# An attention and FFN layer: columns and smaller projection weights loaded first, the gate by Silu, all head and query sums on TensorE, lists laid out anew

## The chip, the cores and the metric

One Trainium2 chip, 8 cores, each running the same program on its own 1/8 of the tokens, with all of the weights. The metric is device time in microseconds of the slowest core. No data passes between the cores. TensorE is called PE here, its weight loads PEld, VectorE DVE, ScalarE ACT, GpSimd POOL, and SyncE, which only issues transfers, SP.

## What is computed

```python
x = x + _layernorm(_L0_attn_ref(_layernorm(x), ...))      # x: 16 x 512 tokens, 128 features
x = x + _layernorm(_L0_ffn_ref(_layernorm(x), ...))

# attention, 16 heads of 8, within one token
xn = _rms(x, g1); Q, K, V = xn @ Wq.T, xn @ Wk.T, xn @ Wv.T
pQ, pK = elu(Q), elu(K); Q1, Q2 = split(pQ); K1, K2 = split(pK)
kv1 = einsum('bshe,bshd->bsed', K1, V) * SCALE            # sums over the 16 heads
kv2 = einsum('bshe,bshd->bsed', K2, V) * SCALE
w1 = einsum('bshe,bsed->bshd', Q1, kv1); w2 = einsum('bshe,bsed->bshd', Q2, kv2)
attn = (1.0 - LAMBDA_INIT) * _rms(w1 - lmb * w2, g2); attn = _rms(attn, g3) + attn
out = gelu(attn @ W1.T) @ W2.T + attn
# FFN, ternary weights, hidden width 512
h = silu(x @ w1.T * s1) * (x @ w2.T * s2)
h = gelu(h @ h1.T * sh1); h = gelu(h @ h2.T * sh2); return h @ w3.T * s3
```

## The kernel before

Each core has 1024 tokens: 8 tiles of 128, worked on in 4 pairs (`PAIR = 2`). The program gives every engine one list of steps, written out by hand as a row of calls at the end of its block; an engine goes through its list in order, and a step that waits for a semaphore holds up all that stands behind it. PSUM has 8 banks, and the table `BANK_USES` says which results follow each other in each bank; `wait_bank_read` makes PE wait until the result before has been read.

A tile goes through these steps. The names are those of the helpers in the code.

- **Head.** SP issues the load of Wq, Wk, Wv and W1 as one tensor (L385), then the columns (per-feature scales and g1, L386), half of x, and the other weights; ACT issues the first two pairs of x (L498). `keep_clock` has PE multiply the identity by itself until there is work. `centre_projections` (L889) multiplies the projection weights by `gained_centre` (L688, which needs the columns), so that the first layer norm's mean and g1 are within them, and ACT copies the result in three pieces to `wqkv_centred` (L515). `transpose_x` and `copy_x_t` bring x to feature-major form, `qkv` (L902) computes the projections, and ACT copies them, scaled by 1/std (L526).
- **Attention.** ACT and DVE compute elu (L534, L537, L745). `kv_products` (L294) forms all products K·V of a tile, 1024 per token, on DVE or POOL; `kv_sums` (L913) adds up the heads on PE, as 16 matmuls of the identity for a pair. `w_products` (L330) and `w_sums` (L928) do the same for the queries, with 8 matmuls for a tile; for the tiles in `W_HALVED`, DVE or POOL first add one half of the products to the other (`w_halves`, L313), and PE has 4 matmuls left. Each of these fp32 matmuls is two rows in the trace. Then come the norm of the heads and of the token (ACT, DVE, POOL), `transpose_attn_3`, `mlp_up` (L949), `mlp_gelu` (L584), `mlp_down` (L962, L963), the layer norm (`block_squares` on ACT, `rstd` on POOL, `block_residual` on DVE), the next one (`mid_squares`, `rstd`, `normalise_mid`, L809), and `transpose_xn2` (L882).
- **FFN.** Activations are split in a high part (fp32r) and the rest, `high` and `low`, so that each product is two fast matmuls. `gate_chunk` (L984) has 8 matmuls for one of 4 chunks of a pair. ACT computes `tanh` of half the first sum (L640), DVE makes silu of it (`silu`, L822) and multiplies by the second (`gate`, L828). `hidden_start` and `hidden_chunk` are the layers h1 and h2 (L1003, L1005), 8 matmuls a chunk, with `gelu` (L657) on ACT. `down` (L1021) is the last product. Last come a layer norm, the residual (`final`, L843) and the store.

ACT holds one table of functions at a time; `load_table` (L546) changes it. Exp and Ln are in one table, Gelu and Tanh in another.

The order of the steps of each engine is what the change touches most. For PE it begins:

```python
keep_clock(10); transpose_x(0); centre_projections(); transpose_x(1); keep_clock(2); qkv(0); qkv(1)
transpose_x(2); transpose_x(3); qkv(2); qkv(3); qkv(4); qkv(5); qkv(6); qkv(7); keep_clock(1); kv_sums(0)
kv_sums(1); w_sums(1); w_sums(0); kv_sums(2); w_sums(2); transpose_attn_3(0); w_sums(3); mlp_up(0)
```

## Time and profile before

| what | us |
| --- | --- |
| median of 3 runs (102.08 to 102.2) | 102.11 |
| the profiled execution's own time | 102.09 |
| its span, by the page (slowest core 99.8; all cores 99.6 to 100.0) | 99.8 |
| what lies around the span | 2.3 |
| PE busy | 92.2 |
| ACT busy | 68.5 |
| DVE busy | 65.3 |
| POOL busy | 42.4 |

The span is the time from the first to the last instruction of the core that the page shows. Busy times are sums over an engine's instructions; matmuls overlap, so that a busy PE says only that some matmul was on its way. "PEld" is the load of a matmul's weights, which overlaps the matmul before it. A name in a row is that of the tensor; `x_t` also stands for the MLP's hidden activations, `w_sb` for W2 and W3, and `h_act` for the outputs of both h1 and h2.

### The profile page before, as it was taken

Reading aid. Unit: us, or ns where it says so; the run is one execution under the profiler, and the core shown is the slowest. Engines: PE = TensorE matmul, PEld = TensorE weight load, DVE = VectorE, ACT = ScalarE, POOL = GpSimd, SP = SyncE. Lnnn points to the kernel's source line nnn. Section 1 sums busy time; section 2 is a strip of 40 time slices with the busy share of each in tenths; the row PEclk is TensorE's granted clock in tenths of the full one; section 3 lists DMA queues with packets and bytes.
Section 4 is the critical chain, followed back from the end, with each engine's and each line's share of the span. In section 5 each row is a group of like instructions: output and inputs, shape, how many; then the busy total and the mean of one; then the engine's idle time right before and its main releaser. Section 6 shows DMA issues by size and latency. Waiting matters only on the chain.

```text
span 99.8 us, 2031 instructions; the slowest of 8 cores (99.6 to 100.0 us)
## 1 busy us (share of the span) xinstructions
PE 92.2 (92%) x716; PEld 86.1 (86%) x716; DVE 65.3 (65%) x164; ACT 68.5 (69%) x191; POOL 42.4 (43%) x76
## 2 busy tenths in 40 slices
PE   3998989999998999799989999999999999999940
PEld 3985649999997899599689799999999999999930
DVE  0077399999699956999983699686889126220201
ACT  3105999960395878899999998787682673534690
POOL 5066300199637955537545468706220281302000
PEclk9999999999999999999999999999999999999998
DMA  2889998996000000000000000000000001010101
GB/s 47 199 130 233 377 300 217 425 412 250 23 7 0 7 0 0 0 0 0 0 7 3 0 0 0 0 7 0 0 0 7 7 0 53 0 53 0 56 10 53
DMA packets 3884, 7.18 MB, mean 72 GB/s; under 512 B 416, under 2 KB 2080, under 8 KB 3616
## 3 DMA queue, kind: packets, MB, share of 16 engines
q1 hardware_dynamic: 3440, 6.70, 21.4%
q10 hardware_dynamic: 432, 0.33, 1.6%
q8 instruction: 7, 0.11, 0.5%
q14 instruction: 5, 0.04, 0.1%
HBM read 3.88 MB, written 0.52 MB: 44 GB/s over the span
## 4 chain that ended last, share of the span: by engine, by line
PE 63%; ACT 17%; DVE 11%; POOL 3%; issue 3%; DVEq 0%; POOLq 0%; ACTq 0%
PE ps L1003 15%; PE ps L1005 15%; PE ps L913 7%; PE ps L984 6%; PE ps L1021 5%; PE ps L878 5%; PE ps L928 4%; ACT L546 4%; DVE kv_prods L294 2%; PE ps L882 2%; PE ps L902 2%; ACT token_factor L573 2%; POOL rstd_attn L448 1%; DVE qkv_sb L745 1%; ACT attn_u L563 1%
## 5 line engine op out<-in xcount | busy, mean ns | idle before, releaser
L657 ACT ACTIVATE h_act<-ps,columns_sb 128x256 f32<-128x256 f32 x32 | 14.9, 474 | 8.6 <-PE ps L1005 8.5
L1003 PE MATMUL ps<-gate_act_hi,h_hi 128*128 128x256 f32 x64 | 16.1, 287 | 0.0
L1003 PE MATMUL ps<-h_act_hi,h_hi 128*128 128x256 f32 x64 | 16.0, 286 | 0.0
L1005 PE MATMUL ps<-gate_act_lo,h_hi 128*128 128x256 f32 x64 | 15.6, 280 | 0.0
L1005 PE MATMUL ps<-h_act_lo,h_hi 128*128 128x256 f32 x64 | 15.6, 280 | 0.0
L913 PE MATMUL ps<-kv_prods,ident 128*128 128x128 f32 x128 | 14.9, 276 | 0.2 <-DVE kv_prods L294 0.2
L913 PEld LDWEIGHTS ps<-kv_prods,ident 128*128 128x128 f32 x128 | 14.5, 192 | 0.3 <-ACT qkv_sb L526 0.3
L1003 PEld LDWEIGHTS ps<-gate_act_hi,h_hi 128*128 128x128 f32 x64 | 12.0, 188 | 0.4 <-issue 0.3
L1003 PEld LDWEIGHTS ps<-h_act_hi,h_hi 128*128 128x128 f32 x64 | 12.1, 188 | 0.2 <-issue 0.2
L1005 PEld LDWEIGHTS ps<-h_act_lo,h_hi 128*128 128x128 f32 x64 | 12.1, 188 | 0.0
L1005 PEld LDWEIGHTS ps<-gate_act_lo,h_hi 128*128 128x128 f32 x64 | 12.1, 188 | 0.0
L928 PE MATMUL ps<-w_prods,ident 128*128 128x128 f32 x88 | 10.8, 277 | 0.3 <-DVE w_prods L313 0.3
L928 PEld LDWEIGHTS ps<-w_prods,ident 128*128 128x128 f32 x88 | 10.2, 192 | 0.5 <-DVE w_prods L313 0.5
L294 POOL TENSOR_TENSOR kv_prods<-qkv_sb 128x1024 f32<-128x1024 f32 x3 | 6.2, 2078 | 10.1 <-DVE qkv_sb L745 10.1
L546 ACT ACT_TABLE_LOAD x7 | 9.0, 1283 | 1.8 <-PEq L1107 1.7
L330 DVE TENSOR_TENSOR w_prods<-qkv_sb,ps 128x1024 f32<-128x1024 f32 x8 | 9.6, 1216 | 0.1
L843 DVE SCALAR_TENSOR_TENSOR x<-ps,rstd_ffn,x 128x128 f32<-128x128 f32 x8 | 2.4, 345 | 10.5 <-POOL rstd_ffn L448 6.5
L367 POOL TENSOR_TENSOR gate_act_lo<-gate_act,gate_act_hi 128x256 fp32r<-128x256 f32 x8 | 5.9, 759 | 7.4 <-DVE gate_act_hi L833 7.4
L984 PE MATMUL ps<-xn_hi,f_hi 128*128 128x256 f32 x32 | 8.4, 296 | 0.0
L1021 PE MATMUL ps<-w_centred,h_act 128*128 128x128 f32 x64 | 8.3, 275 | 0.0
L833 DVE CAST h_act_hi<-h_act 128x256 fp32r<-128x256 f32 x10 | 3.7, 375 | 6.5 <-ACT h_act L657 6.5
L984 PE MATMUL ps<-xn_lo,f_hi 128*128 128x256 f32 x32 | 7.9, 280 | 0.0
(114 smaller groups left out, 209.0 us busy)
## 6 DMA issues: line engine op xcount, KB each, us to landing
h_full<-in_h_t SPq DMA_DIRECT2D x2, 1024.0 KB, 13.8
h_hi<-h_full SPq DMA_DIRECT2D x2, 1024.0 KB, 7.8
f_full<-in_f_t SPq DMA_DIRECT2D x1, 512.0 KB, 9.7
f_hi<-f_full SPq DMA_DIRECT2D x1, 512.0 KB, 8.3
out<-x SPq DMA_DIRECT2D x3, 128.0 KB, 2.1
w_sb<-in_w SPq DMA_DIRECT2D x1, 320.0 KB, 8.9
wqk_sb<-in_wqk SPq DMA_DIRECT2D x1, 256.0 KB, 3.5
xs<-in_x ACTq DMA_DIRECT2D x2, 128.0 KB, 4.2
```

Of the source, the lines that this page charges most:

```text
L294: compute.tensor_tensor(kv_prods[:, t % KV_RING, :].rearrange("p (h e d) -> p h e d", d=HD, e=HD), k_ap, v_ap, ALU.mult).then_inc(kv_prods ...
L330: compute.tensor_tensor(w_prods[:, t % W_RING, :].rearrange("p (e h d) -> p e h d", e=HD, h=H), q_ap, kv_ap, ALU.mult).then_inc(w_prods_re ...
L367: compute.tensor_tensor(act_lo[name][:, p % 2, j, :], act_full[name][:, p % 2, j, :], act_hi[name][:, p % 2, j, :].bitcast(f32), ALU.subtr ...
L546: nc.scalar.preload_act_table_set(functions)
L657: nc.scalar.activation(act_full[name][:, p % 2, j, :], bank(name, p, j)[:, 0:PTOK], ACT.Gelu, scale=scale[:, j:j + 1]).then_inc(full_ready ...
L878: nc.tensor.matmul(ps[:, BANKS - 1, 0:PT], ident[:, :], ident[:, :], start=True, stop=True)
L913: last = nc.tensor.matmul(kv_bank(p), ident[:, :], parts[:, :, h, :], start=(h == 0), stop=(h == heads_left - 1))
L928: last = nc.tensor.matmul(tile_of(bank("attn", t // PAIR), t), ident[:, :], parts[:, e, :], start=(e == 0), stop=(e == parts_left - 1))
L984: last = nc.tensor.matmul(to, weight, tokens, start=(part is xn2_hi), stop=(part is xn2_lo))
L1003: nc.tensor.matmul(to, w_hi[what][:, w_at], act_hi[source][:, p % 2, k, :], start=(k == 0), stop=False)
L1005: last = nc.tensor.matmul(to, w_hi[what][:, w_at], act_lo[source][:, p % 2, k, :], start=False, stop=(k == NC - 1))
L1021: last = nc.tensor.matmul(to, act_full["h2"][:, p % 2, k, token], w23_centred[:, 1 + k, :], start=(k == 0), stop=(k == NC - 1))
```

## The change

- **Loads.** The columns are now SP's first transfer. Wq, Wk and Wv (192 KB) are loaded without W1 (64 KB), which SP issues only after pair 1 of x has landed; all other weights stand behind that wait. All of x, and the rows, are issued by ACT.
- **Start.** PE's fillers multiply a tile of zeros, which DVE writes as its first instruction, instead of the identity from POOL. There are 8 ahead of the centring matmul, which now comes ahead of the first transposes. DVE, no longer ACT, copies the three pieces of the projections, behind the statistics of pairs 0 and 1; ACT copies x_t of pairs 0 and 2.
- **Gate.** ACT computes Silu of the first sum (scale `f1_scale`), and DVE has one multiply left for a chunk: 16 instructions of L822 go. POOL's two instructions that made the halved scales go too. Silu is in a table of its own, so that ACT has 9 table loads instead of 7.
- **Sums.** `TILES_ON_PE` lists all 8 tiles, so that the new code for sums on DVE isn't used; `W_HALVED` goes from 5 tiles (0, 3, 5, 6, 7) to 6 (2 to 7). kv_products on POOL are those of tiles 5 and 4 (before: 4, 6, 7).
- **Memory.** `attn_u` now lies in the memory of `x1`, and W1 has a tensor of its own.
- **Lists.** All engines' lists, the table of the banks, and which engine takes a step are laid out anew; a norm's root is split in two steps, and some steps of a pair into steps of a tile.

```diff
-    W_HALVED = (0, 3, 5, 6, 7,)
+    TILES_ON_PE = (0, 1, 2, 3, 4, 5, 6, 7)
+    W_HALVED = (2, 3, 4, 5, 6, 7,)
...
-            sp.dma_start(wqk1_sb[:, :], wqk1).then_inc(wqk1_loaded, 16)
             sp.dma_start(columns_sb[:, :], columns).then_inc(columns_loaded, 16)
-            sp.dma_start(xs[:, PAIR * 2:, :], x_v[:, PAIR * 2:, :]).then_inc(x_loaded[2], 16)
-            sp.dma_start(rows_sb[:, :], rows.partition_broadcast(PT)).then_inc(rows_loaded, 16)
+            sp.dma_start(wqkv[:, :], wqk1[:, 0:3 * E]).then_inc(wqkv_loaded, 16)
+            sp.wait_ge(x_loaded[1], 16)
+            sp.dma_start(w1[:, :], wqk1[:, 3 * E:]).then_inc(w1_loaded, 16)
             sp.dma_start(w23_sb[:, :, :], w23.rearrange("(k p) o -> p k o", p=PT)).then_inc(w23_loaded, 16)
...
-            def tanh(p, j):
+            def silu(p, j):
...
-                nc.scalar.activation(act_full["gate"][:, p % 2, j, :], bank("gate", p, j)[:, 0:PTOK], ACT.Tanh,
-                                     scale=half_f1_scale[:, j:j + 1]).then_inc(tanh_ready, 1)
+                nc.scalar.activation(act_full["gate"][:, p % 2, j, :], bank("gate", p, j)[:, 0:PTOK], ACT.Silu,
+                                     scale=f1_scale[:, j:j + 1]).then_inc(silu_ready, 1)
...
+            def zeros_of():
+                nc.vector.memset(zeros[:, :], 0.0).then_inc(zeros_ready, 1)
...
-            def silu(p, j):
-                dve.wait_ge(tanh_ready, NC * p + j + 1)
-                chunk = act_full["gate"][:, p % 2, j, :]
-                nc.vector.scalar_tensor_tensor(chunk, chunk, 1.0, bank("gate", p, j)[:, 0:PTOK], ALU.add, ALU.mult
-                                               ).then_inc(silu_ready, 1)
-
             def gate(p, j):
...
-                nc.vector.scalar_tensor_tensor(chunk, bank("gate", p, j)[:, PTOK:], gate_scale[:, j:j + 1], chunk,
+                nc.vector.scalar_tensor_tensor(chunk, bank("gate", p, j)[:, PTOK:], f2_scale[:, j:j + 1], chunk,
...
-            pe.wait_ge(ident_ready, 1)
+            pe.wait_ge(zeros_ready, 1)
...
-            keep_clock(10); transpose_x(0); centre_projections(); transpose_x(1); keep_clock(2); qkv(0); qkv(1)
...
+            keep_clock(8); centre_projections(); transpose_x(0); transpose_x(1); qkv(0); qkv(1); transpose_x(2)
...
+            w_sums(0); w_sums(1); w_sums(2); w_sums(3); kv_sums(2); transpose_attn_3(0); total_rests(); keep_clock(1)
+            mlp_up(0); keep_clock(6); transpose_attn_3(1); mlp_down(0); mlp_up(1); w_sums(5); mlp_down(1); w_sums(4)
+            kv_sums(3); transpose_xn2(0)
```

How the instructions move. First, DVE from its start to the first elu, before (L688 is `gained_centre`, L735 and L739 are the statistics, L716 `copy_x_t`, L745 elu):

```order
L688 TENSOR_SCALAR gained_centre<-centre,columns_sb 128x128
L735 BN_STATS in_parts<-xs 128x6 x2
L739 BN_AGGR in_stats<-in_parts 128x2 x2
L735 BN_STATS in_parts<-xs 128x6 x2
L739 BN_AGGR in_stats<-in_parts 128x2 x2
L716 COPY x_t<-ps 128x256 x2
```

and with the change, where L800 and L804 are the statistics and L754 the copy of the projections:

```order
L744 MEMSET zeros 128x128
L750 TENSOR_SCALAR gained_centre<-centre,columns_sb 128x128
L800 BN_STATS in_parts<-xs 128x6 x2
L804 BN_AGGR in_stats<-in_parts 128x2 x2
L800 BN_STATS in_parts<-xs 128x6 x2
L804 BN_AGGR in_stats<-in_parts 128x2 x2
L754 TENSOR_SCALAR wqkv_centred<-ps 128x16x8
L754 TENSOR_SCALAR wqkv_centred<-ps 128x8x16 x2
```

The copy of the projections has come to DVE, behind the statistics of pair 1, which wait for that pair's x; the copy of pair 0's x_t has gone to ACT.

Second, PE from `w_sums` of the first tiles on, before:

```order
L928 MATMUL ps<-w_prods,ident 128x128 x12
L913 MATMUL ps<-kv_prods,ident 128x128 x16
L928 MATMUL ps<-w_prods,ident 128x128 x8
L882 MATMUL ps<-ident,attn 128x128 x2
L928 MATMUL ps<-w_prods,ident 128x128 x4
L949 MATMUL ps<-attn_3t,wqk_sb 128x256
```

and with the change (L995 is `w_sums`, L980 `kv_sums`, L948 the transposes, L944 fillers, L1017 `mlp_up`, L1030 and L1031 `mlp_down`):

```order
L995 MATMUL ps<-w_prods,ident 128x128 x24
L980 MATMUL ps<-kv_prods,ident 128x128 x16
L948 MATMUL ps<-ident,attn 128x128 x2
L1004 MATMUL ps<-rest_sums,ones_col 1x1 x3
L944 MATMUL ps<-zeros 128x128
L1017 MATMUL ps<-attn_3t,w 128x256
L944 MATMUL ps<-zeros 128x128 x6
L948 MATMUL ps<-ident,attn 128x128 x2
L1030 MATMUL ps<-centre,attn_3t 128x128
L1031 MATMUL ps<-w_centred,x_t 128x128
```

All sums of tiles 0 to 3 now stand ahead of `kv_sums(2)`, six fillers stand ahead of the second `transpose_attn_3`, and the sums of tiles 4 and 5 come behind it.

Third, DVE between the norm of the first heads and `block_residual(0)`, before:

```order
L793 SCALAR_TENSOR_TENSOR attn<-token_factor,rstd_tok,attn 128x128 x2
L745 SCALAR_TENSOR_TENSOR qkv_sb<-exp_part,qkv_sb 128x2x256
L313 TENSOR_TENSOR w_prods<-w_prods 128x512
L725 COPY attn_3t<-ps 128x256
L330 TENSOR_TENSOR w_prods<-qkv_sb,ps 128x1024 x2
```

and with the change (L862 is the end of pair 0's norm, L387 that of pair 1, `tokens(1)`):

```order
L862 SCALAR_TENSOR_TENSOR attn<-token_factor,rstd_tok,attn 128x128 x2
L795 TENSOR_REDUCE w_sum<-w_sb 128x5
L364 TENSOR_TENSOR w_prods<-qkv_sb,ps 128x1024 x2
L387 TENSOR_TENSOR attn<-attn,token_factor 128x256
L338 TENSOR_TENSOR w_prods<-w_prods 128x512
L319 TENSOR_TENSOR kv_prods<-qkv_sb 128x1024
L338 TENSOR_TENSOR w_prods<-w_prods 128x512
L821 TENSOR_SCALAR has_rests<-ps 1x1
L319 TENSOR_TENSOR kv_prods<-qkv_sb 128x1024
```

What PE's second `transpose_attn_3` waits for, L387, now stands behind a reduction of the weights and two `w_products`.

## Rows read from the trace of the kernel before

**Rows 1.** The page: busy times, DMA in 40 slices, the chain's shares by engine

```profile
PE 92.2 (92%) x716; PEld 86.1 (86%) x716; DVE 65.3 (65%) x164; ACT 68.5 (69%) x191; POOL 42.4 (43%) x76
...
DMA  2889998996000000000000000000000001010101
...
PE 63%; ACT 17%; DVE 11%; POOL 3%; issue 3%; DVEq 0%; POOLq 0%; ACTq 0%
```

**Rows 2.** Windows, slowest core: busy us (instructions), granted clock, DMA share, GB/s

```profile
30.00:42.50 12.50, 11.53 (x98) 10.38 (x97) 10.37 (x23) 9.69 (x32) 8.17 (x11) 1.00 0.01 1
42.50:60.00 17.50, 17.05 (x132) 15.64 (x131) 14.34 (x40) 17.30 (x57) 9.15 (x17) 1.00 0.00 1
60.00:94.40 34.40, 34.40 (x297) 34.39 (x296) 19.28 (x56) 21.09 (x65) 11.74 (x19) 1.00 0.03 10
```

**Rows 3.** The chain in order of time: start us, us, what

```profile
1.51 4.64 PE ps L878 x20
...
6.58 1.09 PE ps L889 x2
...
7.88 0.67 ACT wqkv_centred L515 x2
8.64 1.54 PE ps L902 x4
...
12.87 2.37 DVE kv_prods L294 x2
15.24 0.14 issue
15.38 7.38 PE ps L913 x64
22.76 2.73 PE ps L928 x24
```

**Rows 4.** Timeline of DVE in the head, with [idle before <-releaser]

```profile
4.91 0.29 DVE L688 TENSOR_SCALAR gained_centre<-centre,columns_sb 128x128 f32<-128x128 f32 x1 [4.91 <-DMA columns_sb<-in_columns]
...
6.84 0.48 DVE L735 BATCH_NORM_STATS2 in_parts<-xs 128x6 f32<-128x128 f32 x2 [0.97 <-DMA xs<-in_x]
7.36 0.25 DVE L739 BATCH_NORM_AGGREGATE in_stats<-in_parts 128x2 f32<-128x6 f32 x2
```

**Rows 5.** Core 3: its span, and its first kv_sums from its timeline

```profile
core 3: 99.6 us, clock 1.000
...
14.91 1.35 PE L913 MATMUL ps<-kv_prods,ident 128*128 128x128 f32 x10 [0.16 <-DVE kv_prods L294]
```

**Rows 6.** Groups by line, shapes apart: xcount | busy us, mean ns | idle before

```profile
L546 ACT ACT_TABLE_LOAD x7 | 9.0, 1283 | 1.8 <-PEq L1107 1.7
L822 DVE SCALAR_TENSOR_TENSOR gate_act<-gate_act,ps 128x256 f32<-128x256 f32 x16 | 6.5, 414 | 1.5 <-ACT gate_act L640 1.5
L294 DVE TENSOR_TENSOR kv_prods<-qkv_sb 128x1024 f32<-128x1024 f32 x5 | 6.0, 1219 | 0.0
L330 DVE TENSOR_TENSOR w_prods<-qkv_sb,ps 128x1024 f32<-128x1024 f32 x8 | 9.6, 1216 | 0.1
L313 DVE TENSOR_TENSOR w_prods<-w_prods 128x512 f32<-128x512 f32 x3 | 2.4, 805 | 0.0
L730 DVE TENSOR_REDUCE w_sum<-w_sb 128x5 f32<-128x640 f32 x1 | 0.8, 814 | 0.0
```

**Rows 7.** Timeline of PE in the middle

```profile
40.67 0.38 PE L882 MATMUL ps<-ident,attn 128*128 128x128 f32 x2
...
42.52 0.43 PE L984 MATMUL ps<-xn_hi,f_hi 128*128 128x256 f32 x1
```

**Rows 8.** The chain in order of time: the norm of pair 0, and the end

```profile
29.42 0.61 DVE attn L793 x2
...
94.36 0.47 ACT h_act L657
94.85 1.28 ACT L546
```

369 lines of the change are left out of this document (207 added, 162 removed), and 6 rows, old and new, of the table BANK_USES.

## The prediction

> **What bounds the kernel now.** I read the page first. PE is busy for 92.2 of 99.8 us, and the chain of waits is PE for 63% [rows 1], so PE is the bound on average; the windows say where it isn't. From 60 to 94.4 PE has no idle time at all, from 42.5 to 60 it has 0.45, from 30 to 42.5 one us [rows 2]. The reader is to see that there are three stretches: a head of 15.4 us, in which PE mostly waits or runs fillers, 79 us in which it is nearly full, and a tail of 5.4 us after the last h2 product at 94.36 (gelu, table load, norm, store) [rows 8]. The tail isn't changed. So only three things can move the end: when the head hands over, how many rows PE has to run, and how much it waits. DVE (65.3 us) and ACT (68.5) matter only where PE waits for them.
>
> The sum is made against the profiled execution's 102.09 us, of which 99.8 are the span; the median of the runs is 102.11, so nothing has to be shifted. 0.2% (0.2 us) is about what a measurement of this kernel can tell from no change.
>
> **The head.** Before, 20 rows of fillers held PE from 1.51 to 6.15, two transposes followed, and the centring product ran from 6.58 to 7.67; ACT's copies ended at 8.55, and qkv began at 8.64 [rows 3]. With the change 16 rows at 0.232 (4.64/20) are 3.7 us, from about 0.9, when DVE's zeros can be there, to 4.6. DVE's `gained_centre` waited until 4.91 for the columns [rows 4]; they now go first, so I keep 4.9 as the late bound. 0.29 for it, 1.09 for the product: 6.3 instead of 7.67. The copy is now on DVE behind the statistics of pair 1, and these waited for their x until 6.84 and ended at 7.61 [rows 4]. This is the doubtful step. The other weights are now held back until this x has landed, so I take 5.6 to 5.8 for it and 6.4 for the end of the statistics. No row shows the copy on DVE; the nearest is 0.29 for the same 128x128 in L688 [rows 4], three times 0.86, as on ACT. qkv then starts near 7.25, 1.4 earlier. From qkv to the first kv_sums the instructions are the same (6.74 us, 8.64 to 15.38 [rows 3]): **14.0 instead of 15.38, -1.4**. Bounds: -0.2 if x lands no earlier, -1.9 if it and the columns land one us sooner. That the head reaches the end one to one is seen on core 3: its kv_sums start at 14.91, 0.47 before the slowest core's, and its span is 99.6 [rows 5].
>
> What is late next is DVE. Ahead of the fourth `kv_products` now stand two lambda instructions, an elu and two `second_queries`; by the durations of the rows (1.2 for the products [rows 6]) DVE is done at 17.9 where PE is free at 17.7: **+0.3**.
>
> **PE's rows.** One more tile is halved: 4 matmuls fewer, 8 rows (88 to 80). 24 rows took 2.73 and 64 took 7.38 [rows 3], 0.115 each: **-0.9**. The price is DVE's one more L313, 0.8 [rows 6], which I carry in the next term. The same 64 gate products, 256 hidden products and 64 rows of down remain.
>
> **The middle.** Before, from 15.38 to the first gate product at 42.52 [rows 7], PE ran 128 rows of kv_sums and 72 of w_sums (23.0 us at 0.115) and some 2.5 us of transposes, MLP and flag: about 1.7 of 27.1 us were waits or fillers. With the change: kv_sums(0) to 17.7, (1) from 18.0 to 21.7, w_sums of four tiles (48 rows, 5.5) to 27.2, kv_sums(2) to 30.9. DVE meanwhile does four w_products and two halvings, and is done by 25.3, in time. The heads' norm of pair 0 then ends at about 30.3 (before 30.03 [rows 8]); transposes, flag and `mlp_up(0)` take PE to 32.0. Now PE waits: `transpose_attn_3(1)` needs `tokens(1)`, which on DVE stands behind the reduction of the weights (0.8) and two w_products (1.2 each) [rows 6]: 30.3 + 0.8 + 2.4 + 0.4 is 33.95. The six fillers (12 rows, 1.4 us) stand in that gap and cost nothing while it is there; were tokens(1) early, they themselves would be the cost. From 33.95 PE is full: MLP of pairs 0 and 1, two halved tiles and kv_sums(3), 8.0 us to 42.0. Then it waits for the low part of pair 0, behind `mid_squares(1)`, an added table load (1.28 [rows 6]), the root of the heads of pair 2 and `xn2_high` on ACT: about 43.5 for the first gate product. That is 1.0 later than before, but with `mlp_down(1)` and `transpose_xn2(1)` done (1.1), and 0.9 of PE's rows saved. In waits and fillers PE has about 3.6 us from 14.0 to 43.5 against 1.7 before: +1.9, of which 0.3 is counted above: **+1.6**. Bounds: 0 (all of it is caught up) to +2.6 (each of the two waits half a us longer).
>
> What the Trainium skill says on this: its page "ScalarE: Activation LUTs", under "Table sets: the hidden batching unit", gives about 2.7 us for a table load, and the loads here take 1283 ns [rows 6], so the trace disagrees. By the page's figure the added load alone would push the first gate product back by another 1.4 us; by the row it doesn't.
>
> **The FFN.** DVE loses 16 instructions of 414 ns, 6.6 us [rows 6], POOL two small ones. I cost that at nothing: PE has no idle time from 60 to 94.4 [rows 2], so no wait there is for DVE to give back. ACT gets the second added load, 2.6 us in all for both, on top of 17.3 busy of 17.5 us from 42.5 to 60 [rows 2]; that is where a new wait would be. Going through the lists with the durations above I find PE waits of 0.3 to 0.5 us at the third and fourth `transpose_attn_3`, at h1(1, 1) and at `transpose_xn2(2)`, 1.6 together; the 51.8 us from 42.52 to 94.36 before hold some 2.2 us beyond the rows' own pace. With small handovers that such a count leaves out, I take **-0.1**. Bounds: -1.2 to +1.5. In the second half Silu's and Gelu's loads are a gate phase of two pairs apart, with 24 hidden products queued on PE, which cover them.
>
> **The loads.** w23 and the FFN's weights are issued some 3 us later. The DMA engines are at 8 to 9 tenths from 2.5 us on anyway [rows 1], so I take them to arrive at most one us later, and ACT's sums over them (the flag) have slack until `total_rests`. Cost nothing; up to +0.5 if they hold up ACT ahead of `squares(0)`.
>
> **Sum.** -1.4 + 0.3 - 0.9 + 1.6 - 0.1 = -0.5 us: 102.09 - 0.5 = **101.6 us**.
>
> **The rivals.**
> - **The lists fit better than my count** (24%). Each handover is known to 0.2 us only, and a wait of PE can vanish where DVE, 6.6 us lighter, is ahead. Then the middle costs 0.8 and the FFN gives back 0.8: -1.4 + 0.3 - 0.9 + 0.8 - 0.8 = -2.0, 100.1 to 100.8. Against it: DVE isn't lighter before the first gate product.
> - **The copy of the projections waits for x** (16%), the case that ends slower. If pair 1 lands at 6.84 as before, the statistics end at 7.61 and DVE's copy at 8.5; the head's gain is 0.2 instead of 1.4, and the sum is +0.7: 102.8. It decides from a landing of 6.3 on: then the sum is 0. For it speaks that ACT's queue now has two more transfers that share the engines; against it, that five later ones wait.
> - **PE's waits in the middle and in the FFN grow with ACT's two loads** (14%), +1.5 on the FFN's term or +1 on the middle's: 102.6 to 103.2.
> - **The clock** (4%). The first fillers ran at 0.232 a row and the kv_sums at 0.115, which are the levels of 1.2 and 2.4 GHz [rows 3]. Should PE's 2 to 3 idle us around 32 drop it, the following rows take twice as long, and at the start it ran at the low level for over 4 us: some 2 us lost, 103.6. From 30 to 42.5, with one us of idle time before, the granted clock was 1.00 [rows 2]. The Trainium skill, "TensorE: Matmul & The Clock Gate", Part 1, has an idle array go back to 1.2 GHz; by that rule the result would be this case.
> - **The change does nothing that counts** (7%): gains and waits cancel, within 0.2 us of 102.1.
>
> **How the numbers follow.** My forecast, -0.1 to -1.0, has 35%. Faster by over 0.2%: 0.33 of it, 0.24 of the first rival and a little of the others, 0.57. Slower: 0.16, 0.14 and 0.04 less what overlaps no change, 0.31. The rest, 0.12, is within 0.2%. The range reaches to the first rival's 100.4 and to 103.0, and leaves out the clock and the outer bounds.
>
> **What the profile of the changed kernel would show.** Right: the first kv_sums at 14.0 (wrong over 14.6); DVE's copies of the projections near 6.4; w_sums with 80 rows; an idle stretch of PE of half a us or more ahead of the second `transpose_attn_3` at 34, with tokens(1) as its releaser; the first gate product near 43.5; the last h2 product at 93.8; nine table loads of 1283 ns; DVE's busy time some 6 us lower. Wrong: copies at 7.6 (second rival), rows of kv_sums(3) at 0.23 (the clock), PE idle for over 2 us behind 44 (third rival), or for under 1 (first rival).

## The result, and the profile after

The changed kernel takes **103.03 us** (102.91 to 103.36, 4 runs) against 102.09 for the kernel before (101.76 to 102.20) on the same chip: 1.0102 times as long, interval 1.0069 to 1.0136. The forecast was 101.6, range 100.4 to 103.0. The profiled execution took 102.91 us, its slowest core, 3, spans 101.1.

The page of after, in the lines that answer to [rows 1]: busy times, the DMA engines in 40 slices, the chain's shares.

```profile
PE 92.7 (92%) x714; PEld 86.5 (86%) x714; DVE 64.0 (63%) x159; ACT 70.3 (70%) x190; POOL 35.3 (35%) x68
...
DMA  1754999995000000000000000000000100010012
...
PE 65%; ACT 12%; DVE 8%; DMA 5%; issue 4%; POOL 2%; SPq 0%; DVEq 0%; ACTq 0%
```

DMA is new in the chain. The chain in order of time (start, length, what) says which transfer:

```profile
1.16 5.25 DMA wqkv<-in_wqk
6.46 1.66 PE ps L955 x2
8.14 0.84 DVE wqkv_centred L754 x3
...
16.38 7.40 PE ps L980 x64
...
45.76 3.15 PE ps L1052 x24
...
95.82 1.28 ACT L602
```

The landing of the projections (5.25 us) has taken the place of the fillers of [rows 3] as the head's first link, and the first kv_sums (L980) start at 16.38 instead of 15.38. PE's timeline of the same core shows two losses at once: idle time in brackets, and rows at half the pace behind it.

```profile
1.04 3.79 PE L944 MATMUL ps<-zeros 128*128 128x128 f32 x16 [1.04 <-DVE zeros L744]
6.46 1.65 PE L955 MATMUL ps<-wqkv,gained_centre 128*128 128x384 f32 x2 [1.63 <-DMA wqkv<-in_wqk]
...
9.10 2.07 PE L969 MATMUL ps<-wqkv_centred,x_t 128*128 128x384 f32 x4
...
16.38 7.38 PE L980 MATMUL ps<-kv_prods,ident 128*128 128x128 f32 x64
```

On the slowest core of before, 1, the same view has the centring product at 1.28 and the first qkv at 1.53:

```profile
6.37 1.28 PE L889 MATMUL ps<-wqk_sb,gained_centre 128*128 128x384 f32 x2
```

So the product starts 0.09 later than before (6.46 against 6.37): what the early columns were to bring is gone. The slow rows then add 0.37 and 0.54, which makes the 1.0.

On core 4 of after the low clock is in the granted clock too (column before the last two, a share of full speed: 0.50 from 9 to 11, which is 1.2 GHz); on core 3 that column reads 1.00 beside rows at half pace, so in the head I go by the rows.

```profile
7.00:9.00 2.00, 1.46 (x6) 0.95 (x5) 1.93 (x12) 0.38 (x1) 1.15 (x3) 0.70 0.54 19
9.00:11.00 2.00, 2.00 (x5) 0.98 (x5) 0.53 (x3) 0.71 (x2) 1.54 (x3) 0.50 0.65 157
```

The fillers show that the two cores came to their slow rows in different ways. Each view gives the shortest, median and longest of the 16 filler rows in ns, core 3 first, then core 4 with its product and qkv:

```profile
L944 PE MATMUL ps<-zeros x16: 421/421/579, 1.0 to 4.4; 128*128 128x128 f32 x16
...
L944 PE MATMUL ps<-zeros x16: 274/421/582, 1.0 to 4.4; 128*128 128x128 f32 x16
...
6.05 0.91 PE L955 MATMUL ps<-wqkv,gained_centre 128*128 128x384 f32 x2 [1.39 <-DMA wqkv<-in_wqk]
...
7.94 2.90 PE L969 MATMUL ps<-wqkv_centred,x_t 128*128 128x384 f32 x4 [0.54 <-DVE wqkv_centred L754]
```

On core 3 no filler was faster than 421 ns, where such rows take 275 at the full clock. So the clock didn't fall in the gap there: it hadn't risen when the fillers ended. Cores 0, 2 and 5 are like it. On cores 4 and 6 it rose in the last two fillers, the product behind the gap was fast, and only qkv was slow.

DVE in the head (answers to [rows 4]): the columns are there at 2.8, pair 1 of x only at 6.66.

```profile
2.79 0.29 DVE L750 TENSOR_SCALAR gained_centre<-centre,columns_sb 128x128 f32<-128x128 f32 x1 [1.81 <-DMA columns_sb<-in_columns]
...
6.66 0.49 DVE L800 BATCH_NORM_STATS2 in_parts<-xs 128x6 f32<-128x128 f32 x2 [2.78 <-DMA xs<-in_x]
...
8.14 0.84 DVE L754 TENSOR_SCALAR wqkv_centred<-ps 128x128 f32<-128x128 f32 x3 [0.71 <-PE ps L955]
```

Behind the head nothing has changed in length: from the first kv_sums to the last table load 79.44 us (95.82 - 16.38) against 79.47 before (94.85 [rows 8] less 15.38 [rows 3]). This holds on all cores. For every run below I read two numbers from each of its 8 cores: when the **first kv_sums** start (the head), and the time from there to the last table load (the **body**).

| run | ratio to before | first kv_sums, 8 cores | body, 8 cores |
| --- | --- | --- | --- |
| before | 1 | 14.78 to 15.38 | 79.44 to 79.59 |
| after | 1.0102 (1.0069 to 1.0136) | 14.89 to 16.38 | 79.31 to 79.66 |
| e_fillers | 1.0041 (1.0006 to 1.0077) | 14.30 to 15.46 | 79.27 to 79.50 |
| e_before_gap | 1.0195 (1.0132 to 1.0258) | 13.73 to 16.36 | 79.43 to 79.57 |
| e_no_mid_fill | 1.0298 (1.0263 to 1.0332) | 13.54 to 16.13 | 79.29 to 81.35 |
| e_lambda | 1.0128 (1.0085 to 1.0171) | 13.83 to 16.03 | 79.58 to 79.97 |
| e_fill_lam | 1.0104 (1.0034 to 1.0173) | 14.54 to 15.68 | 79.54 to 79.93 |
| e_fill_lam_act | 1.0047 (1.0004 to 1.0090) | 14.90 to 15.98 | 79.35 to 79.58 |
| e_no_hold | 1.0189 (1.0146 to 1.0232) | 16.09 to 17.85 | 79.37 to 79.69 |
| e_x2_on_sp | 1.0133 (1.0085 to 1.0182) | 13.40 to 17.37 | 79.50 to 79.94 |
| e_old_head | 1.0070 (1.0031 to 1.0108) | 14.76 to 16.03 | 79.44 to 79.74 |
| e_old_order | 1.0078 (1.0040 to 1.0115) | 13.97 to 15.20 | 79.41 to 79.85 |
| e_hold_x2 | 1.0182 (1.0130 to 1.0234) | 14.33 to 18.12 | 79.51 to 80.14 |
| e_hold_x0 | 1.0152 (1.0091 to 1.0213) | 14.37 to 15.25 | 79.54 to 79.79 |
| e_before_loads | 1.0018 (0.9997 to 1.0038) | 14.74 to 17.13 | 79.42 to 79.58 |
| e_before_loads12 | 1.0047 (1.0029 to 1.0065) | 14.62 to 15.88 | 79.44 to 79.61 |
| e_w2_whole | 1.0130 (1.0098 to 1.0162) | 14.24 to 16.29 | 79.64 to 79.80 |
| e_combo | 1.0147 (1.0071 to 1.0224) | 14.21 to 15.64 | 79.54 to 79.96 |
| e_tanh | 1.0658 (1.0579 to 1.0737) | 13.53 to 18.01 | 84.89 to 85.15 |
| e_before_silu | 1.2230 (1.2196 to 1.2264) | 14.43 to 15.35 | 100.24 to 101.78 |

One caution on the ratios: in some executions the last store of single cores landed some 2 us late (last section), which adds to them; the two right columns are free of it. Those columns come from one profiled execution of each run, and the landings differ from one execution to the next, so a few tenths between the slowest cores of two runs show little. The ratios rest on fast executions alone, while the profiled ones of e_before_gap, e_old_head, e_old_order, e_hold_x2, e_before_loads and e_tanh were slow ones, over 1.5% above the fastest of their kernel.

### The profile page after: what moved, and what is told of

Same layout as the page of the kernel before. It is cut to its first block, busy times and chain, and to the rows that moved or that the text cites. A ratio compares the mean times of both kernels' runs of the same rounds, so it can differ in the third digit from the quotient of the medians.

```text
span 101.1 us, 2022 instructions; the slowest of 8 cores (99.5 to 101.1 us)
## 1 busy us (share of the span) xinstructions
PE 92.7 (92%) x714; PEld 86.5 (86%) x714; DVE 64.0 (63%) x159; ACT 70.3 (70%) x190; POOL 35.3 (35%) x68
## 3 DMA queue, kind: packets, MB, share of 16 engines
q1 hardware_dynamic: 3296, 6.30, 17.9%
## 4 chain that ended last, share of the span: by engine, by line
PE 65%; ACT 12%; DVE 8%; DMA 5%; issue 4%; POOL 2%; SPq 0%; DVEq 0%; ACTq 0%
PE ps L1071 15%; PE ps L1073 15%; PE ps L1052 8%; PE ps L980 7%; PE ps L1089 5%; DMA wqkv<-in_wqk 5%; ACT L602 4%; PE ps L995 4%; PE ps L969 3%; PE ps L1030 2%; PE ps L1031 2%; PE ps L955 2%; PE ps L1017 1%; DVE w_prods L364 1%; DVE w_prods L338 1%
## 5 line engine op out<-in xcount | busy, mean ns | idle before, releaser
L716 ACT ACTIVATE h_act<-ps,columns_sb 128x256 f32<-128x256 f32 x32 | 14.2, 475 | 6.2 <-PE ps L1073 5.9
L1071 PE MATMUL ps<-h_act_hi,h_hi 128*128 128x256 f32 x64 | 16.1, 289 | 0.0
L1073 PE MATMUL ps<-gate_act_lo,h_hi 128*128 128x256 f32 x64 | 15.4, 281 | 0.0
L980 PEld LDWEIGHTS ps<-kv_prods,ident 128*128 128x128 f32 x128 | 14.5, 192 | 0.6 <-issue 0.6
L980 PE MATMUL ps<-kv_prods,ident 128*128 128x128 f32 x128 | 14.9, 276 | 0.0
L602 ACT ACT_TABLE_LOAD x9 | 11.5, 1283 | 2.8 <-issue 2.6
L995 PE MATMUL ps<-w_prods,ident 128*128 128x128 f32 x80 | 9.7, 275 | 0.0
L995 PEld LDWEIGHTS ps<-w_prods,ident 128*128 128x128 f32 x80 | 9.4, 192 | 0.1
L1089 PEld LDWEIGHTS ps<-w_centred,h_act 128*128 128x128 f32 x64 | 7.7, 192 | 0.0
L944 PE MATMUL ps<-zeros 128*128 128x128 f32 x34 | 6.4, 351 | 1.0 <-DVE zeros L744 1.0
L890 DVE SCALAR_TENSOR_TENSOR gate_act<-ps,columns_sb,gate_act 128x256 f32<-128x256 f32 x16 | 7.2, 476 | 0.1
```

What stands on the lines that cost most here:

```text
L602: nc.scalar.preload_act_table_set(functions)
L716: nc.scalar.activation(act_full[name][:, p % 2, j, :], bank(name, p, j)[:, 0:PTOK], ACT.Gelu, scale=scale[:, j:j + 1]).then_inc(full_ready ...
L890: nc.vector.scalar_tensor_tensor(chunk, bank("gate", p, j)[:, PTOK:], f2_scale[:, j:j + 1], chunk, ALU.mult, ALU.mult).then_inc(full_ready ...
L944: nc.tensor.matmul(ps[:, BANKS - 1, 0:PT], zeros[:, :], zeros[:, :], start=True, stop=True)
L980: last = nc.tensor.matmul(kv_bank(p), ident[:, :], parts[:, :, h, :], start=(h == 0), stop=(h == heads_left - 1))
L995: last = nc.tensor.matmul(tile_of(bank("attn", t // PAIR), t), ident[:, :], parts[:, e, :], start=(e == 0), stop=(e == parts_left - 1))
```

## The experiments

### The clock of PE in its gaps

**e_fillers**, the changed kernel with more fillers:

```diff
-            keep_clock(8); centre_projections(); transpose_x(0); transpose_x(1); qkv(0); qkv(1); transpose_x(2)
+            keep_clock(14); centre_projections(); transpose_x(0); transpose_x(1); keep_clock(3); qkv(0); qkv(1); transpose_x(2)
```

> The changed kernel with 14 fillers ahead of the centring product instead of 8, and 3 more ahead of qkv(0). Theory A (the head lost the time because PE stood idle until wqkv landed near 6 us and then ran slow rows): the centring product goes from 1.65 to 0.9 us and qkv(0), qkv(1) from 2.1 to 2.9 down to 1.5; the first kv_sums come 0.7 to 1.4 us earlier, near 15.2, and the time is 102.0 to 102.4 (changed kernel 103.0). Rival B (PE's pace in the head is hidden by DVE's statistics or by the rows' landing): first kv_sums stay near 16.2, time within 0.2 of 103.0. Rival C (the middle and the FFN lost it): the same, no change.

The centring product is back at 0.81 to 0.91 and qkv at 1.53 on every core; core 3, PE:

```profile
1.04 4.89 PE L944 MATMUL ps<-zeros 128*128 128x128 f32 x28 [1.04 <-DVE zeros L744]
5.77 0.81 PE L955 MATMUL ps<-wqkv,gained_centre 128*128 128x384 f32 x2
...
7.56 1.53 PE L969 MATMUL ps<-wqkv_centred,x_t 128*128 128x384 f32 x4
```

The slowest first kv_sums come 0.92 earlier (15.46, core 5), although that core's projections landed later (6.75) than those of core 3 in after (6.41): it is the pace of the rows that was mended. By the ratios 0.6% of the 1.0% are gone, and the two intervals just touch.

**e_before_gap**, the counter-test: the kernel before, with `keep_clock(6)` in place of its first `keep_clock(10)`.

> The kernel before with 6 fillers instead of 10 ahead of the first transposes, so that PE's fillers end near 4.3 and PE stands for about 1.8 us until x and the columns are there; nothing else changed. Theory A (an idle PE in the head runs its next rows at the low clock): the centring product takes 1.6 instead of 0.9 to 1.1 us and the first qkv products 2 to 2.9 instead of 1.53 on some cores; kv_sums on the slowest core 0.5 to 1.5 us later than in before, the time the same amount longer. Rival (the low clock in the changed kernel has another cause, such as the zeros that the fillers multiply): rows as in before, no difference in time.

Core 0, PE: the fillers end early, 0.71 idle, and the same two products are slow that are slow in after.

```profile
1.52 2.93 PE L878 MATMUL ps<-ident 128*128 128x128 f32 x12 [1.52 <-POOL ident L409]
5.15 0.69 PE L882 MATMUL ps<-ident,xs 128*128 128x128 f32 x2 [0.71 <-DMA xs<-in_x]
6.05 1.62 PE L889 MATMUL ps<-wqk_sb,gained_centre 128*128 128x384 f32 x2 [0.21 <-DVE gained_centre L688]
...
8.74 2.24 PE L902 MATMUL ps<-wqkv_centred,x_t 128*128 128x384 f32 x4
```

Five cores have the product at 1.62, and the slowest kv_sums come at 16.36, as in after. Four fillers fewer alone bring about what the change suffered from. These fillers multiply the identity, so the zeros aren't the cause, the rival. On the five slow cores all 12 filler rows took 421 ns or more: here too the clock hadn't risen when they ended. Of the 20 rows of before, on its core 1, all took 421 or more as well, but PE went on without a gap, and the second row of its product was already faster (0.64 us for 384 columns, against 0.85 in the slow cores here).

**e_no_mid_fill**, the changed kernel without the six fillers ahead of the second `transpose_attn_3`.

> The changed kernel without the six fillers ahead of the second transpose of attention, so that PE stands for about 1.8 us at 34. By the prediction the fillers cost nothing: no gain without them. Theory F (no effect on the clock either): from the first kv_sums to the table load at the end 79.5 within 0.2. Rival (the clock falls in the gap, as in the head): rows of w_sums and kv_sums behind 35.7 at 0.23 each for some us, and 80.5 or more.

The rival holds, on five of eight cores: their body is 80.93 to 81.35, the other three have 79.29 to 79.31. Windows of core 0, then of core 4 (busy us and instructions of PE, PEld, DVE, ACT, POOL; granted clock; DMA), then two rows of core 0:

```profile
34.00:38.00 4.00, 3.52 (x17) 3.16 (x18) 3.61 (x6) 2.06 (x8) 0.76 (x2) 0.68 0.02 4
38.00:42.00 4.00, 4.00 (x34) 4.00 (x34) 1.38 (x5) 1.77 (x9) 1.36 (x3) 0.89 0.00 0
...
34.00:38.00 4.00, 4.00 (x37) 3.95 (x36) 2.90 (x6) 1.67 (x10) 1.86 (x4) 1.00 0.02 4
```

```profile
34.23 0.41 PE L948 MATMUL ps<-ident,attn 128*128 128x128 f32 x2 [1.68 <-DVE attn L387]
...
37.06 1.91 PE L995 MATMUL ps<-w_prods,ident 128*128 128x128 f32 x8
```

Eight rows took 1.91, where they take 1.05 in after. Here the clock did fall: the granted clock of core 0 is 0.68 from 34 to 38, behind rows at the full clock. The fillers cost nothing, as the three fast bodies (79.29 to 79.31) are at most 0.02 below the shortest of after (79.31), and they hold the clock: without them a gap of 1.6 to 1.7 us costs 1.6 to 2.0 on most cores. The Trainium skill, "TensorE: Matmul & The Clock Gate", Part 1, has an idle array go back to 1.2 GHz; five cores here agree, and three kept their pace through the same gap.

### What DVE does between the projections and the first products

**e_lambda** moves `lambda_products()` and `lambda_sum()` on DVE behind the first two `kv_products`, and `lambda_exp()` on ACT behind `elu_exp(1)`:

```diff
-            statistics_in(3); copy_x_t(1); lambda_products(); copy_x_t(3); elu(0); kv_products(0); kv_products(1)
-            lambda_sum(); elu(1); second_queries(0)
+            statistics_in(3); copy_x_t(1); copy_x_t(3); elu(0); kv_products(0); kv_products(1); lambda_products()
+            elu(1); lambda_sum(); second_queries(0)
```

> The changed kernel with lambda_products behind kv_products(1) on DVE and lambda_exp behind elu_exp(1) on ACT. In the profile of the change core 1 had its wqkv early, but DVE stood 2.9 us at lambda_products until the rows landed at 11.2. Theory: this is a second wait of the head, which shows only on cores whose wqkv comes early; the slowest core (16.38) had its rows in time, so the median moves by 0 to -0.3 us, and no core's DVE waits for rows ahead of elu(0). Rival: the rows are what most cores wait for, -0.5 us or more.

It aims at this row of core 1 in after, on which DVE stood for the rows tensor while PE waited for its first products:

```profile
11.26 0.16 DVE L761 TENSOR_TENSOR lam_work<-rows_sb 128x2 f32<-128x2 f32 x1 [2.92 <-DMA rows_sb<-in_rows]
```

Six cores now start at 13.83 to 14.74, but cores 0 and 2, whose qkv ran at the low clock, at 16.03 and 15.64. A wait was removed on cores that were early; the end is set by the late ones.

**e_fill_lam** has both edits.

> 14 fillers instead of 8 ahead of the centring product, 3 more ahead of qkv(0), and the lambda products and their Exp moved behind kv_products(1) and elu_exp(1). Theory A (the lost time is two things in the head: PE's rows at the low clock after its wait, and DVE standing at the lambda products for the rows tensor): with both mended the first kv_sums start at 14.0 to 14.9 on every core, and the load of the table at the end comes 79.3 to 79.7 us after it, so 101.4 to 101.9 us, at or below before. Rival (one of the two edits has no effect on the slowest core, which waits for the landing of the projections and of pair 1 of x): kv_sums at 15.3 or later on the slowest core and 102.6, as with the fillers alone.

The rival holds: no core is slow in its rows, and the slowest still starts at 15.68. On core 6 the fillers themselves are the bound; all but the last ran at the low clock, from 1.04 to 7.32 us, while the projections were there at 6.21. The same 28 rows took 4.89 in the row above and 6.28 here. Fillers are a bet on a landing: 16 rows are too few, 28 are sometimes too many.

**e_fill_lam_act** has, besides, the copy of the projections on ACT, as before.

> The same with the copy of the projections on ACT, ahead of copy_x_t(0), as in the kernel before. Theory B (DVE's copy waits for the statistics of pair 1, whose x lands at 6.1 to 6.9): the copy starts at the end of the centring product on each core, qkv starts 0 to 0.4 us earlier on the cores whose x is late, and the time is 0.1 to 0.4 us below that of the run with the copy on DVE. Rival (the centring product, which waits for the projections until 5.8 to 6.4, ends no earlier than the statistics, and ACT then has copy_x_t(0) behind the copy): no difference or 0.2 us more.

No gain in the head (14.90 to 15.98): ACT's `copy_x_t(0)` then stands behind the copy, and on core 0 qkv starts 0.36 after the copy's end (8.50, and 7.29 + 0.85), where with the copy on DVE it was 0.10 (7.81, and 6.87 + 0.84). The rival. The ratio is lower than that of e_fill_lam (1.0047 against 1.0104), but the intervals overlap, so the times don't decide.

### The loads

**e_no_hold** leaves out SP's `wait_ge(x_loaded[1], 16)`; **e_x2_on_sp** has SP issue the second half of x and the rows behind the projections, instead of ACT.

> The changed kernel without SP's wait for pair 1 of x: W1, w23 and the FFN's weights are issued at once behind wqkv. If holding them back bought time for wqkv and x, these now land later than 6.4 and 6.7 and the time goes up by 0.3 to 1.0 us. If the transfers ahead were bound by something else, wqkv and pair 1 land where they did (5.8 to 6.9) and the time is within 0.2 us of 103.0.

> The changed kernel with the second half of x and the rows issued by SP behind wqkv, as before the change, instead of by ACT. Theory A2 (wqkv, 192 KB, lands at 6 instead of 4.5 because ACT's queue, with x2 and rows on it, takes half of the DMA engines beside it): wqkv lands at 4.5 to 5.2, the centring product follows at once, the first kv_sums come 1 us earlier, time 101.9 to 102.3. Rival: all transfers are slow in the first 6 us whatever queue they are on: wqkv still lands at 5.8 to 6.4, time within 0.2 us of 103.0.

Without the wait the first kv_sums come at 16.1 to 17.9, and the lambda products, which need the rows, began at 9.8 to 14.2: the wait is worth about 1 us (1.0189 against 1.0102). With ACT's queue relieved the projections took 3.6 to 5.4 us to land, and the first kv_sums came at anything from 13.4 to 17.4: whose queue the other transfers stand in isn't the cause by itself.

What the columns' place costs is seen in the issue rows (kind, KB, us from issue to landing), first core 3 of after, then core 1 of before:

```profile
wqkv<-in_wqk SPq DMA_DIRECT2D x1, 192.0 KB, 5.3
...
wqk_sb<-in_wqk SPq DMA_DIRECT2D x1, 256.0 KB, 3.6
```

A smaller transfer took longer; it is now issued second, at 1.16, beside three of x and the rows. On seven cores of after it took 4.6 to 5.3 (3.1 on core 1), in before 3.5 to 4.8, from 0.4 earlier on. In the four profiled kernels that issue the projections first (32 cores) they took 3.1 to 5.1, in the median 4.0, and landed at 4.7; in the sixteen that issue them behind the columns (128 cores) 3.1 to 6.1, in the median 4.6, and landed at 5.8. The kernels differ in more than this, so that the place in the order is the cause isn't shown.

**e_hold_x2** (12 and 3 fillers, lambda late) has ACT wait for the projections before it issues the second half of x; **e_hold_x0** waits for pair 0 only, and SP holds the rest until the second half is there; it also has the edit of e_combo on ACT (below).

```diff
-            load_x(0); load_x(1); load_x(2); load_rows(); load_table(EXP_AND_LN); copy_x_t(0)
+            load_x(0); load_x(1); load_table(EXP_AND_LN); hold(); load_x(2); load_rows(); copy_x_t(0)
```

> 12 fillers ahead of the centring product, 3 ahead of qkv(0), the lambda products late, and ACT waits until the projections have landed before it issues the second half of x and the rows (256 and 134 KB), which shared the engines with the projections (192 KB) and pair 1 of x. Theory D (the head is bound by the bytes in flight ahead of the projections and of pair 1): the projections land at 4.3 to 5.0 instead of 5.0 to 6.5, pair 1 of x at 4.8 to 5.5, centring starts by 6.0, kv_sums by 14.2 on every core, and the time is 0.5 to 1.2 us below the same kernel without the wait. Rival D2 (the first landings take their 4 to 5 us whatever else is under way): they land as before; rival D3 (the second half of x, needed at 9.0 to 9.5 for its transposes and its statistics, lands at 9.5 or later and becomes the wait): kv_sums at 15 to 16.

> As e_combo with 12 fillers, and the loads held back in two steps: ACT issues the second half of x and the rows when pair 0 of x has landed (about 4), SP issues W1 and all that follows when the second half has landed. Theory D (bytes in flight set the landings): projections at 4.8 to 5.6, pair 1 at 4.8 to 6, the second half at 7.5 to 8.5, kv_sums at 13.9 to 14.6 on every core, 0.5 to 0.9 us below e_combo. Rival D3 (the second half lands at 9.5 or later): kv_sums at 15 to 17. Rival D4 (the weights, 3 us later, now hold up the sums over them on ACT): more than 79.8 from the first kv_sums to the load.

With the longer hold the second half landed up to 5.3 us after its issue, its statistics began as late as 11.15, and kv_sums at up to 18.12 (rival D3). With the shorter one the projections took 3.2 to 4.8 and kv_sums start at 14.37 to 15.25, seven cores by 14.71: theory D in part, 0.13 better than before on the slowest core of this execution. The time didn't follow: the ratio is 1.0152. In the profiled execution (102.72) the last store of core 4, which has the longest span, took 3.2 us; the last stores of the other executions aren't recorded.

**e_old_head** is the changed kernel with the head of before (loads, order, copy on ACT), with 12 and 2 fillers, the lambda products late and W1 as a transfer of its own; **e_old_order** the same with the new loads.

> The changed kernel with the head of before: projections, W1, columns, the second half of x and the rows in this order on SP with no wait, the first transposes ahead of the centring product, the copy on ACT, 12 fillers, the lambda products late. If all of the +1.0 us is in the head, the first kv_sums are back at 14.7 to 15.4 on the slowest core and the time is 101.8 to 102.3, no different from before. If some of it is in the lists behind the head, the time stays at 102.6 or more with kv_sums at 15.4.

> The loads as changed, but PE, ACT and DVE in the head in the order of before: 12 fillers, the first transposes ahead of the centring product, the copy of the projections on ACT, no copy_x_t(0) on ACT, the lambda products late. If the new order of the loads is what helps: kv_sums at 14.3 to 15.3, 0.3 to 0.7 earlier than in e_old_head, whose columns landed at 5.5 to 7.0. If the columns weren't the bound (the projections and x are): as in e_old_head, 14.8 to 16.0.

e_old_head came to 16.03, over its bound of 15.4, since there the columns, behind one more transfer, came late: `gained_centre` started at 5.4 to 7.0 (4.9 to 6.2 before). With the new loads the slowest core starts at 15.20: within these lists early columns brought the slowest first kv_sums forward by 0.8 in the two profiled executions. The times don't show it (1.0070 and 1.0078). The old order of the steps (15.20, with 12 and 2 fillers) came 0.5 ahead of the new one in e_fill_lam (15.68, with 14 and 3), but there the two fillers more were the bound, so that the order costs anything isn't shown.

**e_before_loads** takes the loads alone into the kernel before; **e_before_loads12** has two fillers more.

```diff
-            sp.dma_start(wqk1_sb[:, :], wqk1).then_inc(wqk1_loaded, 16)
             sp.dma_start(columns_sb[:, :], columns).then_inc(columns_loaded, 16)
-            sp.dma_start(xs[:, PAIR * 2:, :], x_v[:, PAIR * 2:, :]).then_inc(x_loaded[2], 16)
-            sp.dma_start(rows_sb[:, :], rows.partition_broadcast(PT)).then_inc(rows_loaded, 16)
+            sp.dma_start(wqkv, wqk1[:, 0:3 * E]).then_inc(wqk1_loaded, 16)
+            sp.wait_ge(x_loaded[1], 16)
+            sp.dma_start(w1, wqk1[:, 3 * E:]).then_inc(w1_loaded, 16)
```

> The kernel before with the changed order of the loads alone: columns, projections, the wait for pair 1 of x, W1 and the rest on SP; all of x and the rows on ACT. In the changed lists with the old order of the head this gave kv_sums at 14.0 to 15.2 against 14.8 to 16.0 with the old loads. Theory G (the early columns are worth 0.3 to 0.8 on the slowest core, as the projections' landing lets them): kv_sums at 14.0 to 15.1, and 101.3 to 101.9 us. Rival (10 fillers end before the projections land on some cores, whose first rows then run at the low clock; or the last store, late by some 2 us on single cores in the runs with other heads, takes it back): 102.3 to 103.5.

> The same with 12 fillers instead of 10. If the low clock is what is lost in e_before_loads, this one has qkv at 1.53 on every core and kv_sums at 14.2 to 15.2, 0.3 to 0.6 us faster than e_before_loads; if not, up to 0.3 us slower, since two more fillers stand ahead of the first transposes.

The median was 102.16 against 101.99, ratio 1.0018 (0.9997 to 1.0038): no difference that can be measured. The columns were there by 3.0 to 3.8, two to three us earlier than before, and the centring product started at 6.2 to 7.3, no earlier than before (6.2 to 6.7), since on seven cores the projections took 4.7 to 6.1 us. The rival was there on one core of the profiled execution: core 1 had 0.53 idle, the product at 1.65 and its first kv_sums at 17.13; the ratio over the executions doesn't show it. With 12 fillers the fillers are the bound on core 1:

```profile
1.51 5.49 PE L882 MATMUL ps<-ident 128*128 128x128 f32 x24 [1.51 <-POOL ident L409]
...
7.22 0.94 PE L893 MATMUL ps<-wqk_sb,gained_centre 128*128 128x384 f32 x2
```

### The body

**e_w2_whole**: `W_HALVED = (3, 4, 5, 6, 7,)`, and no `w_halves(2)` on DVE.

> The changed kernel with the queries' products of tile 2 not halved: 8 rows of w_sums more on PE (0.9 us at 0.115), one halving of 0.7 us less on DVE. By the sum of the prediction the rows' term is worth its 0.9: from the first kv_sums to the table load at the end 80.4 us instead of 79.5. Rival E (these rows stand ahead of PE's waits at the second transpose of attention, 34 to 36, and at the first gate product, which DVE and ACT set, and so are absorbed): 79.5 within 0.2.

79.64 to 79.80, mean 79.71 against 79.44: eight rows worth 0.9 us of PE return 0.27. The rest is absorbed by waits behind them, as the rival said.

**e_combo**: e_fill_lam, with `xn2_high(0)` ahead of `head_rstd_of(2)` on ACT.

> 14 fillers and 3 more, the lambda products late, and ACT makes the high part of pair 0's second norm right behind the table load instead of behind the root of the heads of pair 2. PE's transposes for it ended at 44.44, ACT took it up at 44.84, so the first gate product can start 0.4 earlier. If that wait is on the path: from the first kv_sums to the load at the end 79.1 instead of 79.5, and with the head mended 101.6 to 102.2 us. Rival (the root of the heads, 0.5 later, is what the norm of pair 2 waits for): 79.4 to 79.7, nothing gained.

Mean body 79.70 against 79.66 in e_fill_lam: nothing gained, the rival.

**e_tanh**: the gate as before in the new lists (tanh with half the scale, silu on DVE just ahead of the multiply, the SILU loads out, 7 loads). **e_before_silu**: Silu in the old lists, with a table load wherever ACT's list changes between gate and Gelu, 23 in all.

> The gate as before: tanh on ACT in the table that also holds Gelu, two instructions for a chunk on DVE (16 more of 414 ns), the scales on POOL, 7 table loads instead of 9; all else as changed. It prices the Silu by itself. Theory C (what the gate's edit gives back on DVE and costs on ACT is hidden, PE is full from the first gate product on): within 0.3 us of the changed kernel. Rival C1 (DVE's 6.6 us would show): 0.5 to 2 us slower than the changed kernel, with PE waiting for DVE between 45 and 65. Rival C2 (the two loads cost PE time): 0.3 to 1.3 us faster, most of it ahead of the first gate product and at the second gate phase.

> The kernel before with its lists as they are and the gate by Silu: 16 instructions of 414 ns fewer on DVE, and, since the old list of ACT mixes gates with Gelu, 23 table loads instead of 7, so 20.5 us more on ACT. ACT had 38.4 busy of 51.9 us from 42.5 to 94.4, so it becomes the bound there: 7 to 14 us more from the first kv_sums to the load at the end (86 to 94), 109 to 116 us. Rival (ACT's slack takes in most of the loads): under 84.

e_tanh's body is 85.0, **5.6 us longer** than in after, on every core, beyond C1's 2. Windows of core 0, e_tanh, then after:

```profile
44.00:60.00 16.00, 14.91 (x109) 13.12 (x108) 14.44 (x38) 13.41 (x38) 5.56 (x8) 1.00 0.00 1
...
70.00:80.00 10.00, 8.91 (x63) 7.70 (x63) 9.11 (x23) 5.09 (x16) 3.07 (x5) 1.00 0.00 1
```

```profile
44.00:60.00 16.00, 15.13 (x123) 14.31 (x121) 13.73 (x35) 15.77 (x46) 5.93 (x9) 1.00 0.01 2
...
70.00:80.00 10.00, 10.00 (x85) 9.98 (x84) 7.84 (x22) 8.51 (x22) 3.23 (x5) 1.00 0.04 15
```

PE gets through 14 instructions fewer in the first gate phase and 22 fewer in the second, while DVE is busy for 90%; the instructions, not the busy time of PE, show it. In the old lists Silu is far worse: 124.59 us, ratio 1.223 (1.2196 to 1.2264), the body 100.2 to 101.8, also beyond the 86 to 94 that were expected. On core 6 the loads take 29.5 us, and from 60 to 75 ACT is busy for 14.80 of 15 while PE gets through 44 instructions (130 in before) at a mean granted clock of 0.67. So part of the loss is PE's low clock; how much isn't separated:

```profile
L546 ACT ACT_TABLE_LOAD x23 | 29.5, 1283 | 2.1 <-PEq L1081 1.7
...
60.00:75.00 15.00, 9.64 (x44) 8.86 (x45) 5.27 (x14) 14.80 (x27) 4.16 (x7) 0.67 0.00 0
```

The four bodies side by side: old lists with tanh 79.5, with Silu about 101; new lists with tanh 85.0, with Silu 79.4. Neither gate nor lists can be judged alone; each list fits its gate. Both crossings put the other gate into a list as it stood; lists laid out anew for them might cost less, and weren't tried. The Trainium skill, "ScalarE: Activation LUTs", under "Table sets: the hidden batching unit", has calls be grouped by set; these runs agree: with 16 loads more by mixing (20.5 us on ACT at 1283 ns each) the body was some 22 us longer, and the two more of the change, in phases, stand in a body no longer than before.

## Why the prediction was wrong

It was wrong in sign and size: -0.5 us forecast, +0.94 measured, by two errors that partly cancel.

**The head, -1.4: measured +1.0 (15.38 to 16.38).** The failed step is "0.29 for it, 1.09 for the product: 6.3 instead of 7.67", from columns at 4.9. First, it has no term for the landing of the projections. Before, these landed at 4.3 to 5.5, under the fillers' cover, so that no row of the chain named them; I took the cover for granted where the change ends it at 4.83. They landed at 6.41 (1.16 + 5.25), so that the product started at 6.46 and not at 5.19, 1.3 later; the columns at 2.8, better than I had them, bought nothing there. Second, "1.09 for the product" and the unchanged 6.74 to kv_sums took PE's pace as that of before (1.09 is a piece of the chain; the whole product took 1.28 there); with 16 filler rows, then 1.63 of idle time, the product took 1.65 and qkv 2.07, together 1.1 us over my terms. These two make the 2.4 between 14.0 and 16.38. I had put a clock rival in the middle, where fillers stand, and none in the head, where the change takes them away. Third, pair 1 of x landed at 6.66, not at 5.6 to 5.8. As the rival "the copy waits for x" had it, that is past 6.3; but DVE's copy then waited for PE (0.71) and not for the statistics, so x isn't what decided. e_fillers (0.92 back on the slowest core) and e_before_gap (1.0 lost by fewer fillers alone) show the clock's part; the -1.4 itself isn't there in any version: the earliest first kv_sums of the slowest core of any version are at 15.20.

**DVE late for the second kv_sums, +0.3:** not there. All 64 rows of kv_sums(0) and (1) ran in 7.38 without a gap.

**PE's rows, -0.9:** 80 rows as counted, but worth 0.27 (e_w2_whole). I took them at full price without asking in which wait they end.

**The middle.** The time from the first kv_sums to the first gate product came as forecast, 29.4 (45.76 - 16.38) against 29.5, but in part by luck: the second transpose came 19.4 behind the first kv_sums and not 19.95, and the stretch behind it took 10.0 and not 9.55. The waits stood where I had put them. PE's second transpose waited for tokens(1), behind the reduction and two w_products on DVE, with the six fillers within the gap; the idle time left behind them was 0.27, where I had given half a us or more as the sign. The first gate product waited for the low part:

```profile
32.20 0.81 DVE L795 TENSOR_REDUCE w_sum<-w_sb 128x5 f32<-128x640 f32 x1
...
32.93 2.34 DVE L364 TENSOR_TENSOR w_prods<-qkv_sb,ps 128x1024 f32<-128x1024 f32 x2
...
33.99 1.50 PE L944 MATMUL ps<-zeros 128*128 128x128 f32 x12
...
35.19 0.42 DVE L387 TENSOR_TENSOR attn<-attn,token_factor 128x256 f32<-128x256 f32 x1
...
35.75 0.41 PE L948 MATMUL ps<-ident,attn 128*128 128x128 f32 x2 [0.27 <-DVE attn L387]
...
43.05 1.28 ACT L602 ACT_TABLE_LOAD   x1
44.35 0.32 ACT L609 ACTIVATE head_ln<-head_ss,eps_col 128x32 f32<-128x32 f32 x1
...
45.76 0.35 PE L1052 MATMUL ps<-xn_hi,f_hi 128*128 128x256 f32 x1 [0.55 <-DVE xn_lo L882]
```

No clock was lost here, and e_no_mid_fill shows that the fillers are why: the mechanism of the clock rival exists, its place was covered.

**The FFN, -0.1:** I had 50.8 from the first gate product to the last load (94.3 - 43.5); it took 50.06. So my count, with 1.6 us of waits found by going through the lists, was 0.7 too high, and my reason for costing DVE's 6.6 us at nothing, that PE had no idle time in the old trace, reads a list made for tanh: in the new lists, as they stand, they are worth 5.6 (e_tanh). Body in all: +0.9 forecast (0.3 - 0.9 + 1.6 - 0.1), 0.0 measured.

**The added loads** are there, and ACT's busy time is 1.8 higher. The 2.7 us for a load that the prediction cites from the Trainium skill, "ScalarE: Activation LUTs", "Table sets: the hidden batching unit", would show as time beside the 1283 ns; ACT went on at once (the load from 43.05 to 44.33, the next instruction at 44.35, above).

```profile
L602 ACT ACT_TABLE_LOAD x9 | 11.5, 1283 | 2.8 <-issue 2.6
L995 PE MATMUL ps<-w_prods,ident 128*128 128x128 f32 x80 | 9.7, 275 | 0.0
```

**What stays open:** no version beat the kernel before, and how much of each ratio is the late last store isn't separated. Why the projections take anything from 3.1 to 6.1 us to land, by core and run, isn't settled: neither queue nor order decides it alone, and holding others back helps only in part.

## What to carry to other kernels

A transfer that lands under the cover of fillers or other work is on no chain of waits; before such cover is shortened or a wait ahead of it removed, look up its landing and put it into the sum. Fillers ahead of a landing are a bet with two sides: too few, and the work behind runs at the low clock, too many, and they are the wait; remove one term on the slowest core and see which core is slowest then. A choice of activation and the order of a list are one change: price them together, or each will look wrong.
